# Eight-bit sums of ternary weight tiles: from VectorE to GpSimd, with another distribution of the weight work over the steps

**Profile.** How to read it: one execution, slowest core, us unless ns; L and a number is a source line. 1 busy time by engine, 2 the same in 40 slices (tenths; PEclk the granted TensorE clock), 3 DMA queues, 4 the chain that set the end, 5 groups by cost and what they waited for, 6 DMA issues and landing times.

```text
span 1954.6 us, 46142 instructions; the slowest of 8 cores (1934.3 to 1954.6 us)
## 1 busy us (share of the span) xinstructions
PE 1819.5 (93%) x17360; PEld 1172.2 (60%) x17360; DVE 1262.9 (65%) x2008; ACT 924.1 (47%) x1764; POOL 89.2 (5%) x123
## 2 busy tenths in 40 slices
PE   3789999999998888898898999999999999999999
PEld 1455566556655655555555667484848484848484
DVE  1245556555667888888788754757575757575756
ACT  3245565656565565565566544060606060606060
POOL 1000000000000010111111100000000000000000
PEclk9778899999999999999999999999999999999999
DMA  9944535453556666576666464212121213030301
GB/s 166 190 118 115 136 98 131 138 155 98 132 140 152 151 165 171 148 167 169 151 153 160 144 183 148 85 46 86 46 90 41 82 49 99 33 100 31 107 24 60
DMA packets 210302, 227.63 MB, mean 116 GB/s; under 512 B 141316, under 2 KB 157860, under 8 KB 209192
## 3 DMA queue, kind: packets, MB, share of 16 engines
q1 hardware_dynamic: 198840, 196.90, 37.2%
q0 software_dynamic: 11248, 27.79, 6.6%
HBM read 157.01 MB, written 47.19 MB: 104 GB/s over the span
## 4 chain that ended last, share of the span: by engine, by line
PE 72%; DVE 7%; ACT 6%; issue 5%; DMA 4%; another core or an unknown queue 3%; SPq 1%; DVEq 0%; ACTq 0%
PE pD L700 12%; PE pD L681 7%; PE pU L966 7%; PE pU L944 7%; PE pB L966 6%; PE pB L944 5%; PE pD L744 5%; PE pS L966 4%; PE pS L944 4%; DMA wstage<-w 3%; PE pT L966 3%; PE pT L944 3%; PE pD L730 1%; ACT V_tm L1026 1%
## 5 line engine op out<-in xcount | busy, mean ns | idle before, releaser
L1244 DVE TENSOR_TENSOR M_sb<-pU,consts_s 128x512 bf16<-128x512 f32 x128 | 82.4, 685 | 106.8 <-PE pU L802 106.7
L700 PE MATMUL pD<-wv_sb,xn_fm 128*128 128x512 bf16 x512 | 124.9, 388 | 21.2 <-ACT V_tm L1026 20.0
L1032 ACT ACTIVATE e_scr<-pD 128x512 f32<-128x512 f32 x128 | 75.1, 594 | 136.5 <-PE pD L700 136.3
L700 PE MATMUL pD<-wgc_sb,xn_fm 128*128 128x512 bf16 x512 | 135.2, 412 | 0.0
L681 PE MATMUL pD<-xn_fm,wq_sb 128*128 128x256 f16 x1024 | 124.8, 280 | 9.8 <-DMA xn_fm<-xn_tm 4.6
L700 PE MATMUL pD<-wgk_sb,xn_fm 128*128 128x512 bf16 x512 | 128.0, 395 | 1.2 <-issue 1.2
L1145 ACT ACTIVATE cpx<-pU 128x512 f32<-128x512 f32 x38 | 22.7, 597 | 223.3 <-PE pU L944 216.2
L744 PE MATMUL pD<-wo_sb,attn 128*128 128x512 bf16 x512 | 119.8, 383 | 8.2 <-ACT V_tm L1026 7.8
L681 PE MATMUL pD<-xn_fm,wk_sb 128*128 128x256 f16 x1024 | 122.3, 280 | 4.2 <-DMA wk_sb<-wk 4.2
L966 PE MATMUL pB<-W2q,h_fm 128*128 128x512 fp8e4 x512 | 115.7, 379 | 0.0
L681 PEld LDWEIGHTS pD<-xn_fm,wq_sb 128*128 128x128 bf16 x1024 | 99.3, 100 | 25.9 <-issue 12.1
(11 more groups left out here) (187 smaller groups left out, 4009.9 us busy)
## 6 DMA issues: line engine op xcount, KB each, us to landing
wstage<-w SPq DMA_DIRECT2D x96, 512.0 KB, 5.3
wstage<-w SPq DMA_DIRECT2D x64, 256.0 KB, 4.1
xB_sb<-x SPq DMA_DIRECT2D x32, 512.0 KB, 4.3
y<-xB_sb SPq DMA_DIRECT2D x32, 512.0 KB, 4.1
x_sb<-x SPq DMA_DIRECT2D x31, 512.0 KB, 5.2
ypart<-out_sb SPq DMA_DIRECT2D x32, 256.0 KB, 3.6
yp_sb<-ypart SPq DMA_DIRECT2D x32, 256.0 KB, 2.5
xnpart<-xn_fm SPq DMA_DIRECT2D x14, 512.0 KB, 6.4
```

The lines of the kernel that those rows point to most:

```text
L700: mm = e.matmul(out[:, :], xn_fm[(cc // 2) % 2][:, at:at + 128], W[n][:, D * k + 512 * h:D * k + 512 * (h + 1)], start=(kind == "v" and k ...
L1032: e.activation(e_scr[:, 512 * h:512 * (h + 1)], src[:, :], AF.Exp, scale=-1.0).then_inc(s_ev, 1)
L1244: return e.tensor_tensor(four(dst, 128), four(src[:, :], 128), mask[:, None, :].to_broadcast([128, 4, 128]), ALU.mult)
```

**Starting point.**

- time, median of 3 runs: 1950.02 us (1947.26 to 1959.17)
- profiled execution, its own time: 1956.64 us
- span of its slowest core: 1954.6 us (cores 1934.3 to 1954.6)
- granted TensorE clock, cores of the profiled execution: 0.971 to 0.985 of full speed
- busy share of the span: PE 93%, DVE 65%, ACT 47%, POOL 5%
- chain that ended last: PE 72%, DVE 7%, ACT 6%, issue 5%, DMA 4%

**Computes.**

```python
xn = _layernorm(x, axis=-1)                       # x: 4096 x 1024 per core
# attention: 16 heads of 64; q, k, v and two sigmoid gates are projections of xn
def step(carry, inp):
    S_K, C_QV, G = carry
    ...
    return ((S_K, C_QV, G), o_t)
y_attn = scan(step) @ W_o
# feed-forward: FF = 4096
def _ternary(w):
    scale = jnp.maximum(jnp.mean(jnp.abs(w)), 1e-08)
    return jnp.clip(jnp.round(w / scale), -1.0, 1.0)      # the value of the forward pass
h = gelu(xn @ _ternary(W1).T + b1)
y_ffn = h @ _ternary(W2).T + b2
y = x + y_attn + y_ffn
```

**Change tried.**

`combine` moves word for word from VectorE's program to GpSimd's, where it stands ahead of the stores of the same slot. `tern_slots` changes too: slots 0 to 64 lie at five steps of every chunk (1, 2, 3, 6, 7 of even and 1, 2, 3, 5, 7 of odd ones), which takes chunks 0 to 12; the slots after them lie at four steps of every chunk from chunk 13 on (1, 2, 6, 7 of even and 1, 5, 6, 7 of odd ones), 134 in all, the last in chunk 30, step 1.

```diff
 def tern_slots(CH):
-    where = [(c, s) for c in range(CH) for s in ((1, 2, 6, 7), (1, 2, 3, 5, 7))[c % 2]]
-    return {w: j for j, w in enumerate(where[:135])}
+    where = [(c, s) for c in range(CH) for s in ((1, 2, 3, 6, 7), (1, 2, 3, 5, 7))[c % 2]][:65]
+    c0 = where[-1][0] + 1
+    where += [(c, s) for c in range(c0, CH) for s in ((1, 2, 6, 7), (1, 5, 6, 7))[c % 2]]
+    return {w: j for j, w in enumerate(where[:134])}
...
             def gpsimd_a(e):
...
+                def combine(v, m):
+
+                    t = [st[(4 * v + i) % ST][:, :] for i in range(4)]
+                    o = [cmb[:, QT * i:QT * (i + 1)] for i in range(4)]
+                    turned = [(q_turn[(4 * v + i) % ST], 16 * ((4 * v + i) // ST + 1)) for i in range(4)]
+                    w1 = v < 8
+                    if m == 0:
+                        e.wait_ge(*turned[0])
+                        e.wait_ge(*turned[1])
+                        if v > 0:
+                            e.wait_ge(s_comb, 4 * v)
+                            e.wait_ge(q_c01, 16 * v)
+                        e.tensor_tensor(o[0], t[1], t[0], ALU.add if w1 else ALU.subtract,
+                                        saturate=False).then_inc(s_comb, 1)
...
                         j = tern_at.get((c, s), 0)
+                        if 69 <= j < 133:
+                            combine((j - 69) // 4, (j - 69) % 4)
                         if j >= 71 and (j - 71) % 4 == 0 and (j - 71) // 4 < 16:
                             store_comb((j - 71) // 4, 0, q_c01)
...
             def vector_a(e):
...
                     if 65 <= j < 129:
                         to_int(j - 65)
-                    if 69 <= j < 133:
-                        combine((j - 69) // 4, (j - 69) % 4)
```

More of the change, by code:

```diff
@@ L622, in store_plain @@
                                 src if v < 8 else four(src, QT)).then_inc(q_pl[i % ST], 16)
+                def combine(v, m):
[11 more added lines that the diff above has]
+                                        saturate=False).then_inc(s_comb, 1)
+                    elif m == 1:
+                        e.wait_ge(*turned[2])
+                        e.tensor_tensor(o[1], t[2], t[1], ALU.subtract,
+                                        saturate=False).then_inc(s_comb, 1)
+                    elif m == 2:
+                        e.wait_ge(s_comb, 4 * v + 1)
+                        if v > 0:
+                            e.wait_ge(q_c23, 16 * v)
+                        x, y = (o[0], t[2]) if w1 else (t[2], o[0])
+                        e.tensor_tensor(o[2], x, y, ALU.subtract,
+                                        saturate=False).then_inc(s_comb, 1)
+                    else:
+                        e.wait_ge(*turned[3])
+                        e.wait_ge(s_comb, 4 * v + 3)
+                        e.tensor_tensor(o[3], t[3], o[2], ALU.subtract,
+                                        saturate=False).then_inc(s_comb, 1)
                 def store_comb(v, b, done):
@@ L1322, in thresholds @@
                     e.wait_ge(s_thr, 1)
[L1324 to L1353, removed]
                 def tern(c, s):
```

**Forecast.** The prediction took TensorE to bound the kernel: 60% of 29 us extra idleness in the ternary stage, 17 us, would come back, so 1950 - 17 = 1933 us, with 1912 to 1957 us in 8 of 10 cases.

**Outcome.** The edit cost 3.3% of the run time.

The kernel after the change took 2016.09 us (median of 4 runs), the kernel before beside it 1949.01 us: 1.0334 times as long, 95% interval 1.0293 to 1.0375. A run of any kernel here is now and then disturbed by a lower clock on one die; ratios leave such runs out, and where a run has no ratio its undisturbed times are given.

The account below looks back on a forecast made before the run.

Parts of the forecast that it names:

- TensorE bounds the kernel and VectorE's lateness is what it waits for in the stage of the ternary tiles: At 700 to 1100 us TensorE idles 11.6%; VectorE rounds late, ScalarE evicts late, TensorE waits 19.2 us for free PSUM.
- The change takes 78 us off VectorE: In the ternary stage, 64 sums of 1.22 us leave VectorE, 78 us, mostly off the path.
- a possible slowing of GpSimd: On GpSimd some slowing under contention was possible, since the longest `spread` took 1.26 us against 1.06 us.
- A sum takes 2.1 to 2.5 us on GpSimd: Estimated from `spread`, 1.06 us for 512 elements; four sums of 1024, about 9 us per chunk, fit GpSimd.
- 60% of the ternary stage's extra idleness of TensorE, 17 us, comes back: TensorE's idleness, 11.6% less 5.4%, over some 475 us is 29 us; 60% of it, 17 us, was to be won.
- This drag: VectorE's waits for tile loads, 20.4 us in 6, from slots two steps apart; steps 5 and 7 repeat that.
- Fewer tiles per chunk help, a longer stage costs a little: In the ternary stage nine tiles per two chunks thin to eight, and the stage grows by a chunk or two.
- The strongest way to the other side: GpSimd's 8-bit sums several times slower, `st` free late, SyncE stops before transposes: about 1985 us; slower by over 1% had 0.14.

**Why the prediction was wrong.**

The measured change: the kernel took 1.0334 times as long (1.0293 to 1.0375), some 65 us more; 1933 us, a gain of 17 us, had been forecast, with 1957 us as the upper end.

**The main cause.** While one of the 64 sums runs on GpSimd (2.0 to 2.5 us, reading two SBUF tiles), VectorE's operations with two SBUF inputs, and its one-input copies and scalings, that come behind it stand until it has ended. The sums fall on the worst place: GpSimd waits in order in front of its `R_sb` product for the write of ScalarE that also releases VectorE's products of keys and queries for the next chunk, and then runs its pile of sums while VectorE makes these. Those two products and the small copy behind them took 114.1 us between 500 and 1210 us, 28.9 us before; the mask behind them came late, TensorE waited up to 5.6 us at a time for it, and in the chunk looked at its granted clock was 0.69 in the mean around such a stop. Two runs show the cause. With all but the first four sums cut to 64 of 1024 columns and all waits, signals and stores kept, the kernel took 1.0026 times the time of the one before. With each sum replaced by writes of zero that occupied GpSimd about as long (139.7 us between 700 and 1100 us, against 129.0) but read nothing, it took 1.0028 times, and the query product was at 0.68 us, where the sums had made it 2.40 us. That the place matters was shown by one added wait, which starts the pile only when the three operations are done: 1.0124 with all sums on GpSimd, so about two thirds of the loss (2.1 of 3.3%) hung on this one coincidence.

The Trainium skill states the rule: "SBUF — State Buffer", section "Who interferes with whom", has a VectorE instruction with two SBUF inputs contend with a GpSimd instruction that reads SBUF, not with one that only writes it, and the faster two-port forms of copy and scaling with either. The traces agree on these counts: against reading sums both kinds stretch, against fills the query product stayed at 0.68 us while rounding went from 0.69 to 0.91 us and the copy of 8 columns from 0.16 to 0.66 us, and masks with one operand in PSUM stayed at 0.68 us throughout. The page also has the one that issues first keep the port. Where GpSimd had been idle, the trace agrees: in the 15 cases of the kernel after in which a sum began during such an operation, VectorE kept its pace and it was the sum that took longer, up to 2.52 us. One of them (kernel after; start us, us, and in brackets the idle time before):

```profile
1115.22 0.69 DVE L1330 TENSOR_SCALAR wstage<-wstage 128x1024 f32<-128x1024 f32 x1
1115.26 2.52 POOL L638 TENSOR_TENSOR cmb<-st 128x1024 fp8e4<-128x1024 fp8e4 x1 [8.07 <-DMA st<-wout]
```

Within a pile it looks otherwise: a copy recorded as started at 864.13 us, 0.56 us ahead of a sum and together with a DMA issue of GpSimd, ended at 866.74 us, behind the sum's end at 866.70 us. Whether GpSimd keeps the port between the instructions of a pile, or its sums begin ahead of their recorded start, is not shown.

**Point by point.**

- *TensorE bounds the kernel and VectorE's lateness is what it waits for in the stage of the ternary tiles:* right as to who is waited for. After the change TensorE's two longest waits there were for VectorE's masks.
- *The change takes 78 us off VectorE:* this is the step that failed. 78 us went and more than 100 us came back on other instructions; VectorE's busy time rose from 1262.9 to 1296.2 us. The forecast saw contention only as a possible slowing of GpSimd (a product of 1.26 us among ones of 1.06 us) and gave it no price on VectorE. The query product gave no sign of it before the change, between 0.675 and 0.692 us in all 32 chunks, but another operation did: a product with two SBUF inputs that takes 0.42 us took 1.28 to 1.29 us in 12 of 64 executions, each beside GpSimd's product of 1.06 us. That row could have priced the collision.
- *A sum takes 2.1 to 2.5 us on GpSimd:* right within 0.1 us, the means of the kinds were 2.02 to 2.23 us. The Trainium skill, "GPSIMD Engine Reference", section 3.1, has 4497 ns for 2048 elements in 32 bits, by an estimate 2.25 us for 1024; the trace agrees.
- *60% of the ternary stage's extra idleness of TensorE, 17 us, comes back:* it does not, even with the sums almost free. Thin sums on GpSimd gave 1.0026 (1.0013 to 1.0038) where the same slots with the sums on VectorE gave 1.0052 (1.0035 to 1.0069): a quarter of a per cent, 5 us. The extra idleness was taken to be VectorE's load. Part of the relief turned into longer waits of VectorE for tile loads, 35.2 us with thin sums instead of 23.6 us with the sums on VectorE (500 to 1210 us); that this is what ate the rest is the likely reading and was not shown by a run of its own. This drag had been named and was sized too small, and its rule was off: the load of a tile is issued in the slot just before the one that uses it, and nearly all the waits stand one step behind the slot that issues the load, at step 2 of odd chunks before and at step 6 of odd chunks with thin sums, not between slots two steps apart.
- *Fewer tiles per chunk help, a longer stage costs a little:* the new slots alone cost 0.52% (0.35 to 0.69%), about 10 us. TensorE then waited 25.8 us in 5 stops, between 700 and 1100 us, for a state update of VectorE; with thin sums on GpSimd the chain of waits shows the load in front of that update queued behind two transposes and a load of `x`. That this queueing is also what the slots alone cost was not tested.
- *The strongest way to the other side was GpSimd several times slower and SyncE held up, 1985 us:* the side was right and the mechanism wrong, since GpSimd kept its pace and the time came back with its hand-offs unchanged.

What stays open: how the remaining 1.2% with the pile held back divides between the slots, which alone cost 0.5%, and the collisions with rounding and with the second small copy (68.3 and 22.8 us, 44.4 and 3.1 us before), and how the loss divides between waiting and the lower clock that follows it. The clock has a visible part: in the profiled execution after the change two cores with much the same collisions (109.1 and 114.1 us for the three operations) ended at 1990.3 and 2011.3 us, at mean granted clocks of 0.975 and 0.959.

**What to carry to other kernels.**

Before work moves from VectorE to GpSimd, list what VectorE runs beside it. Here operations with two SBUF inputs, and SBUF copies and scalings, were held to the end of a GpSimd sum that had begun before them, and operations with one of their inputs in PSUM were not. The trace before the move can show the collision already: look for a VectorE operation whose longest time is far above its median, and for what GpSimd ran just then. Then look at what releases both engines: an in-order engine that waits for an event piles up work and lets it go at that event, just when the other engine is released too; one wait that lets the critical engine go first gave back about two thirds of the loss. An engine that is busy 84% of a stage, as VectorE was here, need not bound it; ask what the stage waits for once that work is gone, here probably in part a load issued one step ahead of its use.

**What the runs showed of the hardware.**

- A VectorE copy of 128x8 elements, 0.16 us alone, took up to 2.85 us beside GpSimd's sums and up to 1.5 us beside its fills: the delay goes by the length of GpSimd's instruction, not by that of the victim.
- The delay falls on the one that begins second, and is uneven because the instructions are. GpSimd's sums took 1.99 to 2.52 us, so they lost at most some 0.5 us to a VectorE operation, while the query product of VectorE went from 0.68 to as much as 3.4 us (longest of 32, 3383 ns) among the sums.
- A fill of 128x1024 8-bit elements took 0.94 to 1.45 us on GpSimd, from half of a two-input sum on.
